# An encoder's residuals made by tokens on GpSimd and added by VectorE, in place of TensorE transposes

### What is the reference?

```python
def _ln(x, g, b):
    m = jnp.mean(x, axis=-1, keepdims=True)
    v = jnp.mean((x - m) ** 2, axis=-1, keepdims=True)
    return (x - m) * jax.lax.rsqrt(v + 1e-05) * g + b

def layer(h, p):
    q = _phi((h @ wq + bq_).reshape(b, s, H, DH))
    k = _phi((h @ wk + bk_).reshape(b, s, H, DH))
    v = (h @ wv + bv_).reshape(b, s, H, DH)
    kv = jnp.einsum('bshd,bshm->bhdm', k, v)
    z = 1.0 / (jnp.einsum('bshd,bhd->bsh', q, k.sum(axis=1)) + 1e-06)
    att = jnp.einsum('bshd,bhdm,bsh->bshm', q, kv, z).reshape(b, s, d)
    h = h + att @ wo + bo_
    h = _ln(h, g1_, be1_)
    y = jax.nn.gelu(h @ w1 + c1_, approximate=False) @ w2 + c2_
    return (_ln(h + y, g2_, be2_), None)

h, _ = jax.lax.scan(layer, x, params)     # 8 layers
return _ln(h, gf, bef)                    # added to the stage's input
```

### Which lines change?

The two transposes per tile that carried the residual are taken out, and with them add_bo and add_c2. GpSimd now makes the residual by tokens: from the normalised rows it multiplies by the norm's scale and adds its shift (128x256 elements, two operations, twice per unit), with the shift and the following bias summed once per layer. VectorE adds the residual to the product in PSUM and writes the sum to SBUF (y1, y2); the norms read it from there. The six vectors that act along features are loaded as rows broadcast over the partitions, 128x768 per layer. The last norm reads the tokens that GpSimd made; its transposes, its ScalarE copy and the last layer's turn_xn2 and copy_h fall away.

```diff
+ROWS = ("g1", "be1", "c2", "g2", "be2", "bo_next")
+ROWS_WIDTH = len(ROWS) * P
...
     def project_out(u):
-        w, attT, h_bo = layer_weights(k, u), k.sb("e2_attT", [P, S]), k.sb(f"e2_h_bo{u % 2}", [P, S])
+        w, attT = layer_weights(k, u), k.sb("e2_attT", [P, S])
         T.wait_ge(k.sem("e2_attT"), u + 1)
-        T.wait_ge(k.sem("e2_h_bo"), u + 1)
         for t in range(QT):
-            to = k.bank[3][:, S + t * P:S + (t + 1) * P]
-            T.transpose(to, h_bo[:, tile(t)], k.ident[:, :])
-            m = T.matmul(to, attT[:, tile(t)], w["wo"], start=False, stop=True, skip_group_check=True)
+            m = T.matmul(k.bank[3][:, S + t * P:S + (t + 1) * P], attT[:, tile(t)], w["wo"], start=True, stop=True)
         m.then_inc(k.sem("e2_out"), 1)
...
     def narrow(u, t):
-        w, hidden, h1_c2 = layer_weights(k, u), k.sb("e2_hidden", [P, NF * S]), k.sb(f"e2_h1_c2_{u % 2}", [P, S])
-        to = k.bank[7][:, tile(t)]
+        w, hidden = layer_weights(k, u), k.sb("e2_hidden", [P, NF * S])
         if t == 0:
-            T.wait_ge(k.sem("e2_h1_c2"), u + 1)
             T.wait_ge(k.sem("e2_gelu"), 2 * u + 2)
             if u:
-                T.wait_ge(k.sem("e2_xn2"), u)
-        T.transpose(to, h1_c2[:, tile(t)], k.ident[:, :])
+                T.wait_ge(k.sem("e2_y2"), u)
         for n in range(NF):
-            m = T.matmul(to, hidden[:, n * S + t * P:n * S + (t + 1) * P], w["w2"][:, tile(n)],
-                         start=False, stop=(n == NF - 1), skip_group_check=True)
+            m = T.matmul(k.bank[7][:, tile(t)], hidden[:, n * S + t * P:n * S + (t + 1) * P], w["w2"][:, tile(n)],
+                         start=(n == 0), stop=(n == NF - 1))
...
-    def leave(c):
-        hT = k.sb("e2_hT", [P, N])
-        T.wait_ge(k.sem("e2_hT"), U2 - B + 2 * c + 2)
-        if c:
-            T.wait_ge(k.sem("e2_left"), c)
-        T.wait_ge(k.sem("e2_exp_q"), min(LEAVE + 2 * c + 1, U2))
-        for t in range(TPC):
-            m = T.transpose(k.bank[0][:, tile(t)], hT[:, c * CH + t * P:c * CH + (t + 1) * P], k.ident[:, :])
-        m.then_inc(k.sem("e2_left_turned"), 1)
...
-    def add_bo(u):
-        V.tensor_scalar(k.sb(f"e2_h_bo{u % 2}", [P, S])[:, :], turned(k, u), layer_weights(k, u)["bo"], None,
-                        ALU.add).then_inc(k.sem("e2_h_bo"), 1)
-
-    def add_c2(u):
-        V.wait_ge(k.sem("e2_h1"), u + 1)
-        if u >= 2:
-            V.wait_ge(k.sem("e2_narrow"), u - 1)
-        V.tensor_scalar(k.sb(f"e2_h1_c2_{u % 2}", [P, S])[:, :], k.sb(f"e2_h1_{u % 2}", [P, S])[:, :],
-                        layer_weights(k, u)["c2"], None, ALU.add).then_inc(k.sem("e2_h1_c2"), 1)
+    def add_residual(name, u, bank, h):
+
+        V.tensor_tensor(k.sb(f"e2_{name}", [P, S])[:, :], bank, h, ALU.add).then_inc(k.sem(f"e2_{name}"), 1)
+        V.wait_ge(k.sem(f"e2_{name}"), u + 1)
+
+    def add_attention(u):
+        V.wait_ge(k.sem("e2_out"), u + 1)
+        V.wait_ge(k.sem("e2_h_tok"), u + 1)
+        add_residual("y1", u, k.bank[3][:, HIGH], tokens(k, u))
+
+    def add_wide(u):
+        V.wait_ge(k.sem("e2_narrow"), u + 1)
+        V.wait_ge(k.sem("e2_h1_tok"), u + 1)
+        add_residual("y2", u, k.bank[7][:, LOW], k.sb(f"e2_h1_tok{u % 2}", [P, S])[:, :])
...
     def left(c):
-        return [k.sb(f"e2_left_{n}{c % 2}", [P, m]) for n, m in (("mean_var", TPC * 2), ("rstd", TPC), ("h", CH))]
+        mean_var, rstd = (k.sb(f"e2_left_{n}{c % 2}", [P, m]) for n, m in (("mean_var", TPC * 2), ("rstd", TPC)))
+        return mean_var, rstd, k.sb("e2_h_tok", [P, N])[:, c * CH:(c + 1) * CH]
 
     def leave_stats(c):
         stats, (mean_var, _, h) = k.sb("e2_left_stats", [P, TPC * 6]), left(c)
-        V.wait_ge(k.sem("e2_left"), c + 1)
+        V.wait_ge(k.sem("e2_h_tok"), U2 + 2 * c + 2)
...
-            V.wait_ge(k.sem("e2_narrow"), g - 2)
-            norm_stats(k, "e2_xn2", g - 3, k.bank[7])
-        if g < U2:
-            add_bo(g)
-        if 2 <= g < U2 + 2:
-            add_c2(g - 2)
+            add_wide(g - 3)
+            norm_stats(k, "e2_xn2", g - 3, k.sb("e2_y2", [P, S]))
         if 1 <= g <= U2:
-            V.wait_ge(k.sem("e2_out"), g)
-            norm_stats(k, "e2_xn1", g - 1, k.bank[3][:, HIGH])
+            add_attention(g - 1)
+            norm_stats(k, "e2_xn1", g - 1, k.sb("e2_y1", [P, S]))
         if 3 <= g < U2 + 3:
-            norm_apply(k, "e2_xn2", g - 3, k.bank[7])
+            norm_apply(k, "e2_xn2", g - 3, k.sb("e2_y2", [P, S]))
         if g < 2 * NC - 2 and g % 2 == 0:
+            if g // 2 + 1 >= XN_RING:
+                V.wait_ge(k.sem("e2_h_tok"), 2 * (g // 2 + 2 - XN_RING))
             ln_apply(k, s, g // 2 + 1)
         if 1 <= g <= U2:
-            norm_apply(k, "e2_xn1", g - 1, k.bank[3][:, HIGH])
+            norm_apply(k, "e2_xn1", g - 1, k.sb("e2_y1", [P, S]))
...
+    def first_tokens(c):
+
+        G.wait_ge(k.sem("ln_xn"), s.ln0 + c + 1)
+        G.tensor_tensor(tiles(k.sb("e2_h_tok", [P, N])[:, c * CH:(c + 1) * CH]), tiles(k.xn(s.t0 + c)[:, :]),
+                        k.w["L2_bo0"][:, :].unsqueeze(1).broadcast_to([P, TPC, P]),
+                        ALU.add).then_inc(k.sem("e2_h_tok"), 2)
+
+    def prepare(layer):
+        rows = layer_rows(k, layer * B)
+        G.wait_ge(k.sem(f"e2_layer_in{layer % 2}"), 32 * (layer // 2 + 1))
+        k.g.count(G.tensor_tensor(rows["be1"], rows["be1"], rows["c2"], ALU.add))
+        k.g.count(G.tensor_tensor(rows["be2"], rows["be2"], rows["bo_next"], ALU.add))
+
+    def scale_and_shift(to, xn, scale, shift):
+        k.g.count(G.tensor_tensor(tiles(to), tiles(xn[:, :]), scale.unsqueeze(1).broadcast_to([P, QT, P]), ALU.mult))
+        G.wait_ge(k.g.sem, k.g.n)
+        return G.tensor_tensor(tiles(to), tiles(to), shift.unsqueeze(1).broadcast_to([P, QT, P]), ALU.add)
+
+    def next_tokens(u):
+        rows = layer_rows(k, u)
+        G.wait_ge(k.sem("e2_xn2"), u + 1)
+        scale_and_shift(tokens(k, u), k.sb("e2_xn2", [P, S]), rows["g2"], rows["be2"]).then_inc(k.sem("e2_h_tok"), 1)
+
+    def middle_tokens(u):
+        rows = layer_rows(k, u)
+        G.wait_ge(k.sem("e2_xn1"), u + 1)
+        scale_and_shift(k.sb(f"e2_h1_tok{u % 2}", [P, S])[:, :], k.sb("e2_xn1", [P, S]), rows["g1"],
+                        rows["be1"]).then_inc(k.sem("e2_h1_tok"), 1)
...
+        if g < 2 * NC - 2 and g % 2 == 0:
+            first_tokens(g // 2 + 1)
+        if 3 <= g < U2 + 3:
+            next_tokens(g - 3)
+        if g < U2 and g % B == 0:
+            prepare(g // B)
+        if 1 <= g <= U2:
+            middle_tokens(g - 1)
...
+            k.nc.sync.wait_ge(k.sem("e2_h_tok"), layer * B)
         k.nc.sync.dma_start(k.sb(f"layer{layer % 2}", [P, LAYER_WIDTH])[:, :],
                             k.d["dram_layers"][layer, :, :]).then_inc(k.sem(f"e2_layer_in{layer % 2}"), 16)
+        k.nc.sync.dma_start(k.sb(f"e2_rows{layer % 2}", [P, ROWS_WIDTH])[:, :],
+                            k.d["dram_rows"][layer, :, :]).then_inc(k.sem(f"e2_layer_in{layer % 2}"), 16)
```

More of the change, by code:

```diff
@@ L388 @@
 LAYER = {"wq": P, "wkv": 2 * P, "wo": P, "w1": FF, "w2": FF, "bkv": 2 * P,
-         "bq": 1, "bq1": 1, "bo": 1, "g1": 1, "be1": 1, "c2": 1, "g2": 1, "be2": 1, "c1": NF}
+         "bq": 1, "bq1": 1, "g1": 1, "be1": 1, "g2": 1, "be2": 1, "c1": NF}
 LAYER_AT = {}
@@ L403, in encoder_layouts @@
                 "w2": a["W2"].reshape(NF, P, D).transpose(1, 0, 2).reshape(P, -1),
-                "bkv": rows(np.concatenate([a["bk"], a["bv"]])), "bq": col(a["bq"]), "bq1": col(a["bq"]), "bo": col(a["bo"]),
-                "g1": col(a["g1"]), "be1": col(a["be1"]), "c2": col(a["c2"]), "g2": col(a["g2"]),
+                "bkv": rows(np.concatenate([a["bk"], a["bv"]])), "bq": col(a["bq"]), "bq1": col(a["bq"]),
+                "g1": col(a["g1"]), "be1": col(a["be1"]), "g2": col(a["g2"]),
                 "be2": col(a["be2"]), "c1": col(a["c1"])}
@@ L408, in encoder_layouts @@
     layers.append(np.zeros_like(layers[0]))
+    rest = {name: f["L2_attn_" + name] for name in ROWS[:-1]}
+    rest["bo_next"] = np.concatenate([f["L2_attn_bo"][1:], np.zeros_like(f["L2_attn_bo"][:1])], 0)
     feature = np.arange(P)
     return {
+        "dram_rows": np.stack([rows(np.concatenate([rest[name][n] for name in ROWS])) for n in range(L2)]),
+        "L2_bo0": rows(f["L2_attn_bo"][0]),
         "dram_layers": np.ascontiguousarray(np.stack(layers), dtype=np.float32),
@@ L2253, in turned, with layer_rows, tokens @@
     return k.sb("e2_hT", [P, N])[:, u % B * S:(u % B + 1) * S]
+def layer_rows(k, u):
+    for name, width in (("hT", N), ("h_tok", N), ("hidden", NF * S), ("kv0", QT * KV), ("kv1", QT * KV)):
+        k.sb(f"e2_{name}", [P, width])
+    rows = k.sb(f"e2_rows{u // B % 2}", [P, ROWS_WIDTH])
+    return {name: rows[:, at * P:(at + 1) * P] for at, name in enumerate(ROWS)}
+def tokens(k, u):
+    return k.sb("e2_h_tok", [P, N])[:, u % B * S:(u % B + 1) * S]
 def att2_tensor(k, s):
     T = k.nc.tensor
+    layer_rows(k, 0)
     def project(u):
```

(23 more changed lines are left out.)

### What does the profiler show before the change?

The page is one execution under the profiler, slowest core; times in us unless marked ns, Lnnn a source line. Parts: engine busy times, 40 slices in busy tenths (PEclk is TensorE's granted clock), DMA queues, the critical chain, the costliest instruction groups (busy, mean ns, idle before and its releaser), DMA issues. The chain is left out here.

```text
span 3699.7 us, 77117 instructions
## 1 busy us (share of the span) xinstructions
PE 3014.4 (81%) x29940; PEld 2320.6 (63%) x29994; DVE 2372.3 (64%) x8684; ACT 1759.9 (48%) x3303; POOL 666.5 (18%) x1005
## 2 busy tenths in 40 slices
PE   4788887747688476999899999999997899758883
PEld 2366664335476354666688888888886566546672
DVE  5856656864377643666577777777776555664447
ACT  0134431123254233444488888888885444313320
POOL 0000000042362521221122222222222000000001
PEclk9879997768898688999999999999998999856775
DMA  5000000003310033000000000000000000000000
GB/s 171 1 2 3 2 3 1 1 28 100 106 29 5 30 108 96 16 14 6 1 1 11 11 11 1 11 11 2 11 1 1 1 1 1 1 1 3 3 3 23
DMA packets 77611, 76.90 MB, mean 21 GB/s; under 512 B 8249, under 2 KB 65986, under 8 KB 77122
## 3 DMA queue, kind: packets, MB, share of 16 engines
q1 hardware_dynamic: 69058, 55.17, 5.0%
q0 software_dynamic: 8192, 16.79, 1.6%
HBM read 45.07 MB, written 26.87 MB: 19 GB/s over the span
## 5 line engine op out<-in xcount | busy, mean ns | idle before, releaser
L136 POOL TENSOR_SCALAR rstd<-mean_var 128x4 f32<-128x4 f32 x96 | 27.8, 290 | 1858.4 <-DVE mean_var L127 1858.4
L2110 DVE SCALAR_TENSOR_TENSOR shared_floats<-bank,L_b,shared_floats 128x512 f32<-128x512 f32 x208 | 155.6, 748 | 239.6 <-ACT shared_floats L2197 238.9
L165 PE MATMUL bank<-ident,xn 128*128 128x128 f32 x320 | 63.8, 333 | 290.6 <-DVE xn L153 204.2
L1641 PE MATMUL bank<-shared_floats 32*128 32x32 f32 (+4 forms) x2048 | 227.8, 351 | 77.3 <-DVE shared_floats L1786 47.6
L2197 ACT ACTIVATE shared_floats<-bank,L_b 128x512 f32<-128x512 f32 x208 | 142.9, 687 | 301.7 <-PE bank L2018 300.6
L2342 PE MATMUL bank<-layer,shared_floats 128*128 128x128 f32 x2048 | 273.6, 277 | 0.0
L2041 PEld LDWEIGHTS bank<-ffn,shared_floats 128*128 128x128 f32 x1664 | 218.4, 193 | 84.3 <-issue 68.4
L1786 DVE TENSOR_REDUCE shared_floats<-bank 128x2 f32<-128x256 f32 (+3 forms) x320 | 134.6, 470 | 192.6 <-PE bank L1655 192.0
L1641 PEld LDWEIGHTS bank<-shared_floats 32*128 32x128 f32 x2048 | 178.2, 222 | 124.5 <-DVE shared_floats L1786 64.7
L2634 ACT ACTIVATE shared_floats<-bank,layer 128x256 f32<-128x256 f32 x512 | 209.2, 470 | 94.4 <-PE bank L2329 94.3
L2342 PEld LDWEIGHTS bank<-layer,shared_floats 128*128 128x128 f32 x2048 | 251.8, 194 | 0.0
(11 more groups left out here) (299 smaller groups left out, 8224.3 us busy)
## 6 DMA issues: line engine op xcount, KB each, us to landing
shared_floats<-bins SPq DMA_DIRECT2D x32, 320.0 KB, 4.2
results<-shared_floats SPq DMA_DIRECT2D x32, 320.0 KB, 3.4
expert_weights<-in_dram_experts SPq DMA_DIRECT2D x32, 312.0 KB, 3.1
layer<-in_dram_layers SPq DMA_DIRECT2D x8, 902.0 KB, 4.6
bins<-zero SPq DMA_DIRECT2D x1, 5760.0 KB, 22.5
ffn<-in_ffn SPq DMA_DIRECT2D x1, 2496.0 KB
bins<-xn,f_bin_row POOLq DMA_INDIRECT x128, 2.2
results<-results,result_rows POOLq DMA_INDIRECT x128
```

The costliest lines, as they stand in the source:

```text
L1641: T.matmul(k.bank[4 + r % 2][:, at_a:at_a + wide_a], q_heads[rows32(r), blk * P:(blk + 1) * P], kk[rows32(r), half_a * BK + begin_a:half_a ...
L2110: V.scalar_tensor_tensor(out=act[:, :], in0=k.bank[3 + g % 2 * 2][:, :], scalar=b13[:, 2 * r + 1:2 * r + 2], in1=act[:, :], op0=ALU.add, o ...
```

### How long did it take before?

| what | value |
|---|---|
| time, median of three | 3704.51 us |
| the profiled execution | 3701.08 us, span 3699.7 us |
| busy over the whole span | PE 3014.4, VectorE (DVE) 2372.3, ScalarE (ACT) 1759.9, GpSimd (POOL) 666.5 us |
| busy from 2500 to 2700 us, in the encoder | PE 199.37, weight loads (PEld) 177.26, DVE 155.38, ACT 179.37, POOL 48.73 of 200 us |
| granted TensorE clock there | 1.00 |
| one unit of the encoder in steady state | 7.72 us (2499.74 to 2507.46 us, first norm_stats to first norm_stats) |

### What was expected?

The prediction took a loop through VectorE and TensorE to bound the encoder: about 0.2 us more per unit, some 27 us over 128 units, less about 3 us at the last norm, plus 10 us for engine delays: 3738 us (3708 to 3785).

### Faster or slower?

Run time went up by 5.2%.

The changed kernel took 3894.4 us (median; 3886.51 to 3902.0) against 3703.98 us for the kernel before on the same chip: ratio 1.0516, 95% interval 1.0501 to 1.053. It is about 190 us slower, where 3738 us (3708 to 3785) had been forecast. One more run of the changed kernel, at a lower granted clock than the others (0.70 against 0.87), took 4237.23 us and is left out. The profiled execution has a span of 3895.6 us against 3699.7.

A forecast was written before the change was run, and what follows sets the result against it.

The forecast's parts named there:

- what bounds the encoder: Encoder's steady state: a loop through VectorE and TensorE sets the 7.72 us unit, not TensorE's load alone.
- The alternative that the prediction named: Encoder: TensorE's stream is the real limit, about 0.25 us a unit saved, some 3672 us; chance of faster 0.13.
- the price of the exchange on VectorE: VectorE's and TensorE's loop: additions, removals, faster apply and fewer transposes net about 0.2 us more per unit, some 27 us.
- 0.93 - 0.50 = 0.43 us: VectorE's loop per unit: two PSUM additions with waits cost 0.93 us; dropping add_bo and add_c2 saves 0.50 us.
- the second apply gives back: VectorE's loop: applying the norm from SBUF should give back about 0.1 us per unit.
- TensorE's part gives back: TensorE's loop: only the transpose ahead of the narrowing product's second half counts, minus 0.14 us, or 0.11 by pitch.
- The 3 us that the last norm was to give back: Last norm: without its transposes it gives back about 3 us.
- the term for the two engines delaying each other: VectorE beside GpSimd: the two seem to delay each other, 10 us added for the whole kernel.
- the sentence that the operations fit into GpSimd's idle time: GpSimd: four 128x256 operations per unit, about 0.45 to 0.6 us each, fit its idle time of over 5 us.

### Why was the prediction wrong?

It had the direction, and the time outside its range: 3738 us (3708 to 3785) forecast, 3894.4 us measured.

**The cause of the outcome.** Three of GpSimd's four operations of 128x256 per unit run beside two operations of VectorE that lie on the loop of the encoder, and hold them up: the apply of the attention norm, the second of the two applies in a unit, 1.55 us in place of 0.73, and the scaling of the attention's masked state, 16 columns wide, 0.71 us in place of 0.23. With the four operations cut to one column, which leaves most of the residual stale, the kernel took 3736.1 us in place of 3894.4. With all four kept whole but started after the masked state it took 3737.6 us. So about 157 of the 190 us are where in the turn GpSimd works, not that it works.

**Right: what bounds the encoder.** The prediction said that a loop through VectorE and TensorE sets the unit, not TensorE's load, and that taking four transposes off TensorE gives back next to nothing. TensorE's busy time fell from 199 to 163 of 200 us while the time rose; its part of the loop gave back 0.17 us, where 0.12 had been put. The alternative that the prediction named, TensorE's stream as the real limit and 3672 us, is ruled out: with GpSimd's work moved the four transposes were gone too, TensorE was busy 186 of 200 us (2400 to 2600 us), and the kernel took 3737.6 us, more than before.

**Right in the sum, not in every term: the price of the exchange on VectorE.** Two additions for two bias additions and a faster apply were reckoned at about 0.2 us per unit net. The unit went from 7.72 us to 7.92 us where GpSimd's operations were cut to one column and to 7.93 us where they were moved; those kernels took 3736.1 and 3737.6 us. Term by term, with one column: the second statistics start 0.37 us later in the unit, where 0.93 - 0.50 = 0.43 us had been put; the second apply gives back 0.13 us, where 0.1 had been put; TensorE's part gives back 0.14 us, where 0.12 had been put. About 0.09 us come in that the sum did not have: GpSimd's reciprocal root takes 0.81 us in place of 0.71 beside the first apply, and it took 0.71 us where that apply read from PSUM. That the sum came out at 0.2 us all the same is partly luck. The 3 us that the last norm was to give back cannot be told apart: from the last masked state to the end of the execution the kernel before takes 864.5 us and the changed one 864.7.

**Wrong: the term for the two engines delaying each other.** The prediction saw the sign of it, an addition of VectorE on 512 columns that took 1952 ns in a stage where GpSimd worked, and added 10 us, which is 0.08 us per unit. It cost 158 us (3894.4 against 3736.1 with one column), and 1.41 us in the unit shown (9.33 - 7.92). The mean of 1952 ns hid what the trace of the kernel before shows one by one:

```profile
1152.54 3.60 POOL L1520 TENSOR_TENSOR shared_floats<-shared_floats,every_fourth 128x2048 f32<-128x2048 f32 x1 [5.33 <-DVE shared_floats L1339]
1153.17 3.52 DVE L1394 TENSOR_TENSOR x<-x,L_bo 128x512 f32<-128x512 f32 x1
...
1175.33 0.68 DVE L1394 TENSOR_TENSOR x<-x,L_bo 128x512 f32<-128x512 f32 x1
```

The same addition takes 0.68 us once GpSimd's operations are over, and 3.52 us beside one of 3.60 us, ending 0.55 us after it. A hold until the end of GpSimd's operation was thus to be seen before the change, and the change starts GpSimd's operations of 0.6 to 0.7 us right where VectorE's apply and masked state run. The second miss is in the sentence that the operations fit into GpSimd's idle time of over 5 us a unit. They do, and it says nothing, since the price is paid by VectorE.

**Overlooked: the moved source.** The change had VectorE write the sum to SBUF and take the norm from there, which the prediction booked as a gain of 0.1 us. It is one (0.60 against 0.73 us for the two tiles), but the same step lays the apply open to GpSimd. With the sum left in PSUM and GpSimd at work right beside it the apply took 0.73 us and the kernel 3797.6 us, 97 us less than with the sum in SBUF. For a gain of 0.13 us the apply became 0.82 us longer (1.55 against 0.73).

These groups show operations that were held beside GpSimd and others that were not: the apply of the kernel before and with the sum left in PSUM, then the reciprocal with GpSimd's work started late (durations: shortest, median and longest, ns), then the feature map of k between 2200 and 2600 us, before and with that late start (busy us, mean ns):

```profile
L2432 DVE TENSOR_SCALAR shared_floats<-bank,shared_floats x512: 398/404/413, 1821.3 to 2854.5; 128x128 f32<-128x128 f32 x171
L2433 DVE TENSOR_SCALAR shared_floats<-bank,shared_floats x512: 401/408/411, 1816.3 to 2940.2; 128x128 f32<-128x128 f32 x171
L2472 DVE RECIPROCAL shared_floats<-shared_floats x128: 353/353/354, 1812.7 to 2864.6; 128x32 f32<-128x32 f32 x128
L2490 DVE SCALAR_TENSOR_TENSOR shared_floats<-shared_floats 128x256 f32<-128x256 f32 x52 | 21.8, 419 | 0.0
L2491 DVE SCALAR_TENSOR_TENSOR shared_floats<-shared_floats 128x256 f32<-128x256 f32 x50 | 44.6, 892 | 0.0
```

The Trainium skill, page "SBUF — State Buffer", section "Who interferes with whom", says that VectorE and GpSimd share one pair of SBUF ports as an exclusive lock for a whole instruction, that a VectorE operation takes it in a 2-port mode (tensor_scalar and copies can) or with two SBUF inputs, and that an operation with one SBUF input outside these modes does not contend. By that rule, the trace agrees at every operation looked at: the apply and the mask's scaling from SBUF (tensor_scalar) were held, the feature map of k with two SBUF inputs too (892 against 419 ns), while the apply from PSUM (408 ns median beside 404 before), the bias addition with one input in PSUM (0.69 us beside a GpSimd operation) and the reciprocal from SBUF (353 ns) were not. The Trainium skill, page "VectorE: DVE Perf Modes", section "Why PSUM operands drop a tier", says that any PSUM operand keeps an fp32 operation out of the 2-port mode. For the tensor this fits 0.73 us from PSUM against 0.60 us from SBUF, and the apply that was not held; but the mask's scaling reads its factor from PSUM and was held all the same (0.71 against 0.23 us), so here the place of the tensor decided, and not that of the factor.

Whether the wait arises in reading SBUF or in writing it was not tried.

### What carries over to other kernels?

Work moved to GpSimd is not free because GpSimd is idle. List the VectorE operations that will stand beside it, and for those that scale from SBUF to SBUF or take two tensors from SBUF add the rest of the GpSimd operation, up to the whole of it, if they lie on the loop. Before taking the move back, try its place: one wait that let GpSimd start when VectorE turns to PSUM operations and to work with idle time behind it was worth 157 us here. It took back most of the loss and made no gain: the kernel stayed 0.85% slower than before the change. And a result that VectorE reads next is safer in PSUM while GpSimd is at work, even where reading it from SBUF is faster by itself.

### What was not expected of the hardware?

- A VectorE operation on 16 columns was held about as long as one on 128: the mask's scaling, 0.23 us alone, took 0.71 us and ended 0.03 us after the GpSimd operation of 0.72 us beside it. The wait ran to the end of GpSimd's operation, whatever the size of the one that was held.
- The two tiles of one apply were held one after the other: 1.55 us in place of 0.60 while GpSimd ran two operations of 0.73 and 0.72 us, VectorE getting in between them. GpSimd's operations were not seen to pay for it: in the layers where they took 0.63 and 0.64 us, within 0.01 us of the shortest in the execution, the apply still took 1.38 us.
- It also goes the other way: GpSimd's reciprocal root on two columns took 0.81 us beside the apply from SBUF, and 0.71 us beside the same apply from PSUM.
- The reciprocal from SBUF to SBUF was not held (353 ns in all 128 of the kernel with the late start), though GpSimd's addition ran over nearly its whole length. All inputs in SBUF is therefore not by itself the condition for a hold.
